# Macaron block on one core: first score pairs, last stores, GpSimd pieces and the order of the first tiles

### What does this kernel compute?

```python
x = x + 0.5 * ffn(layernorm(x), w1, s1, w2, s2, w3, s3)
x = x + attention(layernorm(x), wq, wk, wv, wo)
x = x + 0.5 * ffn(layernorm(x), w1, s1, w2, s2, w3, s3)
...
def ffn(x, ...):
    W1, W3, W2 = dequant_q40(w1, s1), dequant_q40(w3, s3), dequant_q40(w2, s2)
    return (silu(x @ W1.T) * (x @ W3.T)) @ W2.T
def attention(x, wq, wk, wv, wo):
    q, k = rotary(x @ wq.T), rotary(x @ wk.T)
    probs = softmax(causal(q @ k.T * 16 ** -0.5))
    return (probs @ (x @ wv.T)) @ wo.T
```

### What does the change do?

The first two score pairs of attention take banks 3 to 6, TensorE no longer waits there for all dense results to leave their banks, and each pair waits for its own bank. The stores of the last two rotated pairs are issued by SyncE instead of ScalarE. Each product and subtraction of `oprep` on GpSimd becomes four of a quarter of the size, and the four pieces of work in attention are placed four steps earlier. In the first chunk the statistics and the normalisation come ahead of the third unpacked weight tile; the packed weights are loaded ahead of their scales, the products `a` wait for their half of a slot alone, the warm-up products of TensorE are split into 14 and 12, and the `w2` tiles are turned in pairs. The statistics of the third chunk start one unit earlier.

```diff
--- before.py
+++ after.py
@@ -53,7 +53,7 @@
 RINGQ = 3
 RING = 7
 PIECES = 4
-WARM = 20
+WARM = 14, 12
 W2_ROWS = [(0, 4), (10, 15), (21, 26), (32, 37), (4, 10), (15, 21), (26, 32), (37, 43)]
 W2_PARTS = len(W2_ROWS)
 
@@ -91,9 +91,9 @@
 def first_pass_units():
     body, tail = ffn_units(0)
 
-    out = [("unpack", 0, 0), ("unpack", 0, 1), ("unpack", 1, 0)] + [("stat", 0, t) for t in range(CT)] + [
-        ("var", 0), ("prep", 0, 0), ("prep", 1, 0)] + [("norm", 0, t) for t in range(CT)] + [
-        ("turn", 0, t) for t in range(CT)] + [("unpack", 1, 1), ("unpack", 0, 2), ("unpack", 1, 2)]
+    out = [("unpack", 0, 0), ("unpack", 0, 1)] + [("stat", 0, t) for t in range(CT)] + [
+        ("var", 0), ("unpack", 1, 0), ("prep", 0, 0)] + [("norm", 0, t) for t in range(CT)] + [
+        ("turn", 0, t) for t in range(CT)] + [("prep", 1, 0), ("unpack", 1, 1), ("unpack", 0, 2), ("unpack", 1, 2)]
     follows = {("a", 0): [("prep", 0, 1), ("prep", 1, 1)]}
     made = [("b", 0), ("a", 1), ("b", 1), ("a", 2), ("b", 2), ("a", 3), ("y", 0, 0), ("y", 0, 1), ("y", 0, 2), ("y", 0, 3),
             ("a", 5), ("b", 5), ("a", 6), ("b", 6), ("y", 1, 0), ("y", 1, 1), ("y", 1, 2), ("y", 1, 3)]
@@ -105,7 +105,7 @@
         if 6 <= k < 10:
             follows[unit].append(("unpack", 2, k - 2))
     for ht in (0, 4):
-        for k, unit in enumerate([("a", ht + 3), ("b", ht + 3), ("a", ht + 4), ("b", ht + 4)]):
+        for k, unit in enumerate([("a", ht + 3), ("a", ht + 3), ("b", ht + 3), ("b", ht + 3)]):
             follows.setdefault(unit, []).append(("prep", 2, ht + k))
     follows.update({("a", 9): [("prep", 2, 8)], ("b", 9): [("prep", 2, 9)], ("a", 10): [("prep", 2, 10)]})
     for u in body:
@@ -143,7 +143,7 @@
     return [v for i, u in enumerate(body) for v in [u] + after.get(i, [])]
 
 
-TURNS_AFTER = {0: 22, 1: 16, 2: 8, 3: 1, 4: 14, 5: 14, 6: 8, 9: 0, 10: 9, 12: 4, 14: 21}
+TURNS_AFTER = {0: 22, 1: 16, 2: 8, 3: 0, 4: 14, 5: 14, 6: 8, 9: 0, 10: 9, 12: 4, 14: 21}
 LAST_O = 13
 
 
@@ -389,9 +389,10 @@
     def event(u, lo):
         take(("unit", u), 1 if UNITS[u][0] == "turnmax" else 2, lo)
 
+    at = -sum(1 if UNITS[u][0] == "turnmax" else 2 for u in AHEAD) % (RING - BANKS)
     for u in AHEAD:
         event(u, BANKS)
-    at = 0
+    at = BANKS
     for pair in range(2):
         take(("step", 0, pair), 2, 0)
     for g in range(STEPS):
@@ -429,7 +430,7 @@
         out.append(("pre", pair, [at]))
         out += [("alone", None, [i]) for i in range(at + 1, end)]
     out.append(("first", None, []))
-    prepare = {(QUADS - 3) * NS + 3: 0, (QUADS - 3) * NS + 6: 1, (QUADS - 1) * NS + 3: 2, (QUADS - 1) * NS + 6: 3}
+    prepare = {(QUADS - 3) * NS - 1: 0, (QUADS - 3) * NS + 2: 1, (QUADS - 1) * NS - 1: 2, (QUADS - 1) * NS + 2: 3}
     invert = {NS * BQ + 8 + 2 * piece: piece for piece in range(PIECES)}
     for g in range(STEPS):
         out.append(("step", g, [project + prepare[g]] if g in prepare else []))
@@ -489,6 +490,11 @@
 QUERIES_NEED = {(b, g): [(k % GR, G_FREE[k][1]) for u in ITEMS if u[0] == "qk" and u[4] == 1 and u[3] == g and
                          PASSES[u[1]][1] // 2 == b for k in range(G_FIRST[u], G_FIRST[u] + 2)]
                 for b in range(B) for g in range(2)}
+
+
+def late_pair(u):
+
+    return PAIR[u[1], u[2], u[3]] >= len(PAIR) - 2
 
 
 def transfers():
@@ -516,8 +522,8 @@
         for t in range(CT):
             add(AT["y", PASS["f2", c], 2, t] + 1, "out", c, t)
     for u in ITEMS:
-        if u[0] == "qk" and u[4] == 1:
-            continue
+        if u[0] == "qk" and u[4] == 1 and late_pair(u):
+            add(AT["first"] + 1, "qk", u)
         if u[0] == "v":
             add(AT[u] + 1, "v", u)
     for q in range(QUADS):
@@ -799,8 +805,8 @@
                                          ).then_inc(inv_out, 16)
 
                 for w in range(2):
+                    load_packed(w, 0, 2, first_in[w])
                     load_scales(w, 0, HT - 1, scales_in[w])
-                    load_packed(w, 0, 2, first_in[w])
                 for w in range(2):
                     load_packed(w, 2, HT - 1, rest_in[w])
                     load_packed(w, HT - 1, HT, rest_in[w])
@@ -873,6 +879,16 @@
                             sp.wait_ge(f_free, N[job[1]] + 1)
                             sp.dma_start(v_far[at:at + P, :], va[NUMBER[job[1]] % 2][:, :, :].rearrange("p h c -> p (h c)")
                                          ).then_inc(v_out[NUMBER[job[1]] % 2], 16)
+                        elif what == "qk":
+                            _, n, m, g, _ = job[1]
+                            c = PASSES[n][1]
+                            at = c // 2 * C + g * 2 * P
+                            sp.wait_ge(rl_ok, 2 * PAIR[n, m, g] + 2)
+                            for x in range(2):
+                                s = (G_FIRST[job[1]] + x) % GR
+                                for part, far in enumerate(q_far if m == "q" else k_far):
+                                    to = far[at:at + 2 * P, toks(c)].rearrange("(h x i) t -> x h i t", x=2, i=D // 2)[x]
+                                    sp.dma_start(to, gs[s][:, part, :].bitcast(F32)).then_inc(gs_out[s], 16)
                         elif what == "keys":
                             keys(job[1])
                         elif what == "max":
@@ -1022,14 +1038,18 @@
                     elif u[0] == "oprep":
                         k = NUMBER[u]
                         pool.wait_ge(on_in[k % 2], 16 * 2 * KC * (k // 2 + 1))
-                        nc.gpsimd.tensor_tensor(on[k % 2][:, :, :], on[k % 2][:, :, :], sm[k % 2][:, :, :],
-                                                ALU.mult).then_inc(nm_ok, 1)
+                        for c4 in range(KC):
+                            last = nc.gpsimd.tensor_tensor(on[k % 2][:, c4, :], on[k % 2][:, c4, :], sm[k % 2][:, c4, :],
+                                                           ALU.mult)
+                        last.then_inc(nm_ok, 1)
                         if PASSES[u[1]][1] < 2:
                             m = u[1]
                             at = slice(u[2] * PIECE, (u[2] + 1) * PIECE)
                             pool.wait_ge(oh_ok, k + 1)
-                            nc.gpsimd.tensor_tensor(xl[m % 2][:, :, at], on[k % 2][:, :, :],
-                                                    xh[m % 2][:, :, at].bitcast(F32), ALU.subtract).then_inc(ol_ok, 1)
+                            for c4 in range(KC):
+                                last = nc.gpsimd.tensor_tensor(xl[m % 2][:, c4, at], on[k % 2][:, c4, :],
+                                                               xh[m % 2][:, c4, at].bitcast(F32), ALU.subtract)
+                            last.then_inc(ol_ok, 1)
 
                 pool.memset(ident[:, :], 0.0).then_inc(ident_z, 1)
                 pool.memset(table_in[:, :], 0.0).then_inc(table_ok, 1)
@@ -1321,7 +1341,7 @@
                             for entry in [e for e in late if e[0][0] == "qk"]:
                                 later(entry[0])
                                 late.remove(entry)
-                                if entry[0][4] == 1:
+                                if entry[0][4] == 1 and not late_pair(entry[0]):
                                     late.append([("store", entry[0]), 0])
                             act.wait_ge(rl_ok, before("qk", u))
                         nc.scalar.activation(th[k % 2][0:r, :], bank(u)[0:r, :], ACT.Tanh, scale=0.5).then_inc(th_ok, 1)
@@ -1382,7 +1402,7 @@
                         elif entry[1] >= (1 if entry[0][0] == "b" else 2):
                             later(entry[0])
                             late.remove(entry)
-                            if entry[0][0] == "qk" and entry[0][4] == 1:
+                            if entry[0][0] == "qk" and entry[0][4] == 1 and not late_pair(entry[0]):
                                 late.append([("store", entry[0]), 0])
 
                 def add(u):
@@ -1445,7 +1465,11 @@
 
                     for s in slots or slots_of(u):
                         e = ENTRY[u, s]
-                        if e not in ready:
+                        if e.made and u[0] in ("a", "b"):
+                            if (e, u[0]) not in ready:
+                                ready.add((e, u[0]))
+                                pe.wait_ge(f_free, N["prep", "ab".index(u[0]), u[2]] + 1)
+                        elif e not in ready:
                             ready.add(e)
                             if e.made:
                                 pe.wait_ge(f_free, N[e.made_by] + 1)
@@ -1588,7 +1612,7 @@
                             pe.wait_ge(mx_ok, old + part + 1)
                         else:
                             pe.wait_ge(ex_ok, 2 * old + pair[0] + 1)
-                    elif BANK_OF[key][x] >= BANKS:
+                    else:
                         pe.wait_ge(f_free, DENSE_LAST[BANK_OF[key][x]] + 1)
 
                 def turn_max(u):
@@ -1663,9 +1687,13 @@
```

(11 more changed lines are left out.)

### Where does the old version spend its time?

The page is one execution under the profiler, slowest core; times in us unless marked ns, Lnnn a source line. Parts: engine busy times, 40 slices in busy tenths (PEclk is TensorE's granted clock), DMA queues, the critical chain, the costliest instruction groups (busy, mean ns, idle before and its releaser), DMA issues.

```text
span 1425.2 us, 23330 instructions
## 1 busy us (share of the span) xinstructions
PE 1395.2 (98%) x9260; PEld 999.1 (70%) x9260; DVE 806.6 (57%) x1424; ACT 514.1 (36%) x749; POOL 415.5 (29%) x490
## 2 busy tenths in 40 slices
PE   7999999999999999999999999999999999999999
PEld 6778888878888777454554554544687888888887
DVE  6775445543433576688998998884442232444222
ACT  4542221121111111577777767677321111111110
POOL 3541113763221444533223323231221131121111
PEclk9999999999999999799999999989999999999999
DMA  8347988787465876643243355332056676645653
GB/s 291 156 172 259 349 327 309 258 279 251 177 236 206 235 270 216 176 113 93 73 112 90 79 139 125 71 85 70 15 220 223 237 259 242 245 183 189 240 201 124
DMA packets 78155, 270.66 MB, mean 190 GB/s; under 512 B 14624, under 2 KB 26592, under 8 KB 56544
## 3 DMA queue, kind: packets, MB, share of 16 engines
q1 hardware_dynamic: 58272, 225.90, 45.6%
q0 software_dynamic: 9984, 25.44, 7.1%
q10 hardware_dynamic: 9792, 17.83, 3.8%
HBM read 204.11 MB, written 64.49 MB: 188 GB/s over the span
## 4 chain that ended last, share of the span: by engine, by line
PE 89%; DVE 5%; DMA 2%; ACT 1%; issue 1%; POOL 1%; ACTq 0%; SPq 0%; DVEq 0%; POOLq 0%
PE fb L1457 43%; PE fb L1527 16%; PE po L1660 10%; PE fb L1616 7%; PE fb L1642 7%; PE fb L1579 3%; DVE max_half L1237 2%; PE fb L1502 1%; DMA slot<-slots_scratch 1%; PE fb L1601 1%; ACT probs L1397 1%; PE fb L1495 0%; PE fb L1480 0%; DMA packed<-in_w 0%; DMA qs<-ml 0%
## 5 line engine op out<-in xcount | busy, mean ns | idle before, releaser
L1457 PE MATMUL fb<-xh,slot 128*128 128x512 f32 (+1 forms) x1664 | 529.3, 393 | 5.5 <-issue 2.3
L1457 PEld LDWEIGHTS fb<-xh,slot 128*128 128x128 f32 (+1 forms) x1664 | 309.0, 186 | 75.6 <-issue 3.1
L1457 PE MATMUL fb<-xl,slot 128*128 128x512 f32 (+1 forms) x832 | 324.1, 389 | 0.0
L1397 ACT ACTIVATE probs<-fb 128x1024 f32<-128x1024 f32 (+1 forms) x276 | 253.3, 940 | 108.2 <-PE fb L1579 66.1
L1237 DVE TENSOR_REDUCE max_half<-fb 128x1 f32<-128x512 f32 (+2 forms) x448 | 261.2, 642 | 37.2 <-PE fb L1616 26.6
L1004 POOL TENSOR_TENSOR gs<-gb,gs 128x512 fp32r<-128x512 f32 (+1 forms) x88 | 113.6, 1291 | 524.4 <-ACT gs L1352 524.4
L1527 PE MATMUL fb<-slot,gs 128*128 128x512 f32 (+1 forms) x1020 | 243.3, 394 | 1.8 <-DVE slot L1151 1.8
L1527 PEld LDWEIGHTS fb<-slot,gs 128*128 128x128 f32 (+1 forms) x1020 | 188.6, 188 | 45.5 <-issue 4.4
L1327 ACT ACTIVATE th<-fb 128x512 f32<-128x512 f32 (+1 forms) x88 | 52.5, 596 | 414.4 <-PE fb L1457 408.6
L1457 PEld LDWEIGHTS fb<-xl,slot 128*128 128x128 f32 (+1 forms) x832 | 154.7, 186 | 33.0
L1156 DVE SCALAR_TENSOR_TENSOR ub<-th,fb 128x512 f32<-128x512 f32 (+1 forms) x88 | 60.4, 687 | 199.1 <-ACT th L1327 199.1
(11 more groups left out here) (94 smaller groups left out, 1271.3 us busy)
## 6 DMA issues: line engine op xcount, KB each, us to landing
slot<-slots_scratch SPq DMA_DIRECT2D x141, 1024.0 KB, 5.9
slots_scratch<-slot SPq DMA_DIRECT2D x17, 1024.0 KB, 3.9
slots_scratch<-stage SPq DMA_DIRECT2D x8, 1024.0 KB, 10.5
o_scratch<-osb POOLq DMA_DIRECT2D x32, 256.0 KB, 3.7
ks<-kh_scratch SPq DMA_DIRECT2D x44, 128.0 KB, 5.5
qs<-qh_scratch POOLq DMA_DIRECT2D x88, 64.0 KB, 2.6
v_scratch<-va SPq DMA_DIRECT2D x16, 272.0 KB, 2.9
vq<-v_scratch POOLq DMA_DIRECT2D x16, 272.0 KB, 8.0
```

Of the source, the lines that this page charges most:

```text
L1397: nc.scalar.activation(pr[g % 2][:, 2 * pair:2 * pair + 2, 0:width], banks[:, a:a + 2, 0:width], ACT.Exp, scale=SCALE).then_inc(ex_ok, 1)
L1457: last = nc.tensor.matmul(bank, w, x, start=i == 0, stop=i == len(pairs) - 1)
```

### What were the times without the change?

| | |
|---|---|
| measured time, 3 runs | 1428.64 us median, 1424.49 to 1431.35 |
| the profiled execution's own time | 1426.98 us |
| its span in the profile | 1425.2 us |
| TensorE busy | 1395.2 us, 98% |
| VectorE, ScalarE, GpSimd busy | 806.6, 514.1, 415.5 us |
| mean granted TensorE clock | 0.987 |
| chain of waits, share on TensorE | 89% |
| first product of a weight tile with the activations | starts at 20.15 us |
| ScalarE's queue issues four stores of rotated rows | 572.59 to 575.83 us |

### What was expected?

TensorE, busy 98% of the span, was taken as the bound, so only its gaps and clock could give time. Gains of 10 + 4.5 + 1.5 + 2 = 18 us, taken as 15, gave 1413 us, range 1404 to 1424.

### Faster or slower?

Run time went down by 1.0%.

The changed kernel takes 1413.93 us (median of four runs, 1410.53 to 1417.42); the kernel before, run beside it, 1429.59 us. The ratio is 0.9896, with an interval of 0.9857 to 0.9936.

A forecast was written before the change was run, and what follows sets the result against it.

The forecast's parts named there:

- The start of attention: Where attention begins: TensorE's two gaps and the low clock behind them, taken as the largest loss, 10 us to gain.
- two gaps: At attention's start: TensorE's first wait, 1.4 us, should vanish, the second shrink from 1.7 to about 0.8; 2.3 us.
- The clock's term: At attention's start: clock 0.50 for ten microseconds, 0.73 for ten more; this fall should probably go, gaining 7.7 us.
- the sum of 18: Whole kernel: expected gains of 10, 4.5, 1.5 and 2 us added up, before the cut to 15.
- one of the two falls might stay: Clock falls at attention's start and 950 us: one may remain, so 15 us is taken instead of 18.
- The loss at 950 us: In attention: GpSimd's undivided subtraction held VectorE 2.05 us, TensorE idled 1.23, clock fell; at most 6.4 us, 4.5 counted.
- the quarters should let VectorE in: At 950 us: GpSimd's work in quarters lets VectorE's 16-column operation in between; part of the 4.5 us.
- The tail of attention: Last part of attention, bound by ScalarE: should stay as it was, no gain.
- The start and the third weight tile: Kernel start: earlier statistics bring the first product forward, third weight tile ready sooner; together 2 us, partly lost to unpacking.
- The normalisation one unit earlier: Third chunk: starting it one unit earlier should take most of a single 2.3 us wait; 1.5 us.
- The strongest rival: Remaining gaps and moved GpSimd work lower the clock again: 8 us eat gains of about 5; 1431 us; slower given 0.04.
- the case that was given 0.18: Whole kernel: the outcome "same", chance 0.18, beside faster 0.78 and slower 0.04.

### Why was the prediction right?

The forecast was 1413 us, from a sum of gaps in TensorE and of falls of its clock; 1413.93 us were measured, against 1429.59 for the kernel before. **The time fell because TensorE stands less and runs less at its low clock: its waits at the start of attention went from 3.5 to 1.4 us and one of 1.2 us at 950 us is gone, the low clock behind these waits went from 27 to 10 us, and its first product of a weight tile starts 3.5 us earlier.** In the two traces, 10.5 us apart, that is 5.6 us up to the tenth tanh, 4.7 us at the start of attention and 4.3 us where GpSimd's first products run, less 3.4 us at a later wait for a weight tile and about 0.7 us elsewhere. The mechanisms were those of the forecast; the shares were not. That the median meets the forecast to 1 us is luck: errors of both signs met, and single executions spread more widely, from 1410.53 to 1417.42 us in the changed kernel and from 1419.53 to 1431.35 in the kernel before.

**The start of attention was put at 10 us: 2.3 for two gaps and 7.7 for the clock behind them.** The gaps are right as a sum: from the last projection product to the second copy of attention's outputs TensorE idled 3.5 us before and 1.4 after. Their shares are not: with the old banks put back alone the stretch took 29.99 us instead of 29.6, so the gap of 1.4 us ahead of the first scores is worth 0.4 once SyncE has the stores. What TensorE does not wait for there it waits for later, at ScalarE's exponentials. The clock's term was mis-sized twice. The fall was expected to go, and in the changed kernel's trace it stayed, for 10.2 us instead of 17.1: the stretch took 33.33 us instead of 38.07, a gain of 4.7. Only in four other executions with the new banks and SyncE's stores, 29.60 to 29.64 us long, did the fall stay out, a gain of 8.5. And the loss was counted as the missing share of the clock: that makes 5.1 us of 10.2 us at 0.50, and the stretch was 3.7 us longer than without the fall. In the six executions with a fall there, the loss beyond the waits was 0.67 to 0.74 of this count (an estimate from the lengths and TensorE's idle times). Why it is not all of it was not tried.

What goes with the fall at this place is the stores in ScalarE's queue. With them the clock fell in four of four traced executions, whichever banks were used; with the stores on SyncE in two of seven. Four issues took 3.2 to 4.2 us of ScalarE's queue, the exponentials waited behind them, and TensorE's second gap was 1.2 to 2.1 us instead of at most 0.9. These are counts of a few executions; they speak for the stores and do not prove them. That the fall would go was said with a "probably", and 3 us were taken off the sum of 18 because one of the two falls might stay: this one stayed in the trace.

**The loss at 950 us was put down to GpSimd's undivided subtraction holding VectorE, with 4.5 us to be had.** The gain was 4.3 in the two traces, and the cause of TensorE's wait is shown. The kernel before has this operation on GpSimd (timeline) beside VectorE's of 16 columns, and this wait of TensorE (line, what for, us in total, times, longest us):

```profile
949.38 2.36 POOL L1031 TENSOR_TENSOR xl<-on,xh 128x1024 fp32r<-128x1024 f32 x1 [3.47 <-ACT xh L1335]
```

```profile
PE fb L1642 <- DVE rowmax L1237: 1.2, 1, 1.2
```

In three of three executions with undivided pieces at the old places, VectorE's operation of 16 columns took 2.05 or 2.06 us instead of 0.17; in the kernel before it ran from 949.72 to 951.77 and GpSimd's subtraction from 949.38 to 951.74. With quarters at the old places it took 0.41 us, and ended with the first quarter. The Trainium skill (SBUF — State Buffer, Who interferes with whom) says that a VectorE instruction with two SBUF inputs and a GpSimd instruction that reads SBUF lock each other out, the later one blocking until the earlier is finished; the trace agrees, with 2.05 us for an operation of 0.17, to within 0.03 us of the other's end.

But the step "the quarters should let VectorE in" was not what gave the time in the changed kernel: at the new places the two no longer meet. Moving the undivided pieces alone made the stretch 61.65 us, quarters at the old places 61.60, both together 62.51. And most of the gain belongs to the fall of the clock, which does not come each time: without one the collision costs 1.2 us (62.84 against 61.65), TensorE's own wait; with one, 5.1 and 8.3. Against the execution without a fall the changed kernel's stretch is only 0.3 us shorter.

**The tail of attention, forecast to stay, stayed, as two effects that cancel.** Four steps earlier with undivided pieces it took 37.6 us instead of 39.8, in two executions; with quarters there it took 39.7 to 41.1 in five. Four quarters take 2.8 us where one operation takes 2.4, ScalarE's copy waits for them, and the exponentials wait behind the copy. Of the 2.1 us that the quarters gave back in the traced execution about 0.7 are waits of TensorE; the rest goes with a low clock of 3.4 us. The clock fell in the tail in all nine traces in which TensorE's longest wait there was 1.7 us or more, and in neither of the two with less than 1.3. Undivided pieces at the new places are thus worth about 3 us more in these stretches than the change made of them, 0.8 of it in the stretch before; the whole time of the one changed kernel with such pieces, 1413.04 us with falls of the clock elsewhere, does not show it.

**The start and the third weight tile were put at 2 us and gave 5.6.** Their mechanism was right and the term too small. These are, first before and then after, the turning of the activations and the first product with a weight tile (timeline):

```profile
14.91 3.73 PE L1502 MATMUL fb<-ident,xn 128*128 128x128 f32 x16 [2.23 <-DVE xn L1140]
20.15 0.47 PE L1457 MATMUL fb<-xh,slot 128*128 128x512 f32 x1 [1.50 <-DVE xl L1146]
```

```profile
12.38 1.11 PE L1526 MATMUL fb<-ident,xn 128*128 128x128 f32 x8 [1.39 <-DVE xn L1160]
16.62 0.47 PE L1481 MATMUL fb<-xh,slot 128*128 128x512 f32 x1 [1.39 <-DVE xl L1166]
```

The turning starts 2.5 us earlier, and from there to the first product it is 4.2 us instead of 5.2, at a granted clock of 1.00 instead of 0.64. The order of VectorE's work is shown to matter: with the old order alone put back the first product came at 19.61 us, and VectorE had stood 3.22 us for the second matrix's weights with the statistics queued behind; with the new order alone in the kernel before it came at 18.65 instead of 20.15. What the packed weights ahead of their scales and the split warm-up give is open: with both undone the first product came 1.9 us later, at a low clock, but of five executions with both and the new order in place two had a low clock there as well, and one of these lost 2.3 us up to the first tanh (21.88 us instead of 19.63).

Another 2.07 us came between the first and the tenth tanh, in every kernel with the change's remaining parts of the first chunk, and in none without. In the trace of before, TensorE waits there twice for 0.9 us for `w2` tiles, and no longer after:

```profile
PE fb L1527 <- DVE slot L1151: 1.8, 2, 0.9
```

All its idle time in that stretch went from 3.1 to 1.8 us, so that the waits account for 1.3 of the 2.07 us; that the pairs of tiles did it was not tried by itself.

**The normalisation one unit earlier was to take most of a single wait of 2.3 us, for 1.5 us, and cost 0.5 in the trace.** Its size was about right for most executions, 1.1 to 1.3 us in five of six. The wait went, but another came: in all six TensorE waits 1.78 to 1.95 us for a normalised tile, while the copy of a turned tile stands in ScalarE's queue behind the issue of a single store that takes 1.34 to 1.62 us. What sets the traced execution apart is not this wait but the clock, which fell behind it for 3.4 us; its stretch was 1.6 to 1.8 us longer than the other five.

**Not in the forecast: 3.4 us lost near 1070 us.** TensorE waited 2.53 us for a weight tile's DMA instead of 0.84, and its clock fell behind it for 3.4 us: about half of the loss each. Over eleven executions the wait lies between 0.62 and 2.53 us, between 0.62 and 2.06 in kernels with the old program and between 0.86 and 2.53 in the others, and the clock fell behind it in three; so most of it belongs to the execution. Whether the change lengthens it a little is open.

**The strongest rival, a new fall of the clock that eats the small gains and leads to 1431 us, was half right.** The changed kernel's trace has falls at 291 and 1073 us that the kernel before has not, and one in the tail, at 984, that it has too. They did eat gains, but no execution came near 1431. The spread goes with the clock: those of the changed kernel took 1410.53 and 1411.46 us at a mean granted clock of 0.997, and 1416.39 and 1417.42 at 0.992 and 0.993. The chances fitted the forecast time badly: if a kernel counts as faster from 2% on, the measured 1.0% is the case that was given 0.18, and 1413 us itself, 1.1% below the kernel before, would not have been faster either.

### What carries over to other kernels?

Where the clock falls behind a wait, look for what the waiting engine's queue held ahead of the work that ended the wait: stores issued by the engine that also does the exponentials are a cheap thing to move. An operation that for one time takes ten times its usual length may be a collision: find the operation that ends with it. Here it was enough to move one of the two out of the way; cut up as well, the pieces cost more in sum, and whoever waited for the last piece paid. Before a gap is put into a sum, ask what TensorE would wait for next without it: of a gap of 1.4 us only 0.4 was to be had. And before a difference between two traces is put down to a change, look where the clock fell in each: the wait may be the same in both.

### What did the runs show of the hardware?

- The fall of TensorE's clock isn't a fixed consequence of a gap. In the same stretch of program at the start of attention, behind gaps of 0.2 and 0.9 us, the clock fell in two of six executions and stayed in four; behind a gap of 2.1 to 2.3 us at about 300 us it fell in two of five. So a trace of one execution tells what a fall cost in it, and not that the kernel has it each time. What decides it is open.
- What a low clock costs depends on the stretch. Among the dense products near 290 us a low clock of 3.4 us made the stretch 1.6 to 1.8 us longer, its full half; at the start of attention 10.2 us cost 3.7 and not 5.1.
- A GpSimd operation of 1024 columns took 2.37 us and four of 256 columns 2.80 us: about 0.14 us for each further piece.
- The issue of one store of rotated rows, always 256 KB, took from 0.52 to 2.21 us of ScalarE's queue over 648 issues in eleven traces; the median is 0.62.
